# Splitting two key chunks on GpSimd instead of by ScalarE and TensorE, with x stored by chunks and a shorter warm-up, in an eight-core attention and FP6 feed-forward kernel

## What was changed

GpSimd gets the split of key chunks 2 and 3: ScalarE reads each projection once, as fp32, into `k_wide`, and GpSimd makes the three parts in SBUF with four operations. The products that took parts off PSUM go away for these two chunks. Chunk 1 and half of chunk 2 are projected in halves, between other products ahead of the first score step. `x` lies in DRAM as four contiguous chunks of 128 x 512 instead of one 128 x 2048 array. The warm-up has 9 zero products instead of 16, with 2 more behind the folds of keys and query, and the value fold and its copy come later. The order of the side work in the opening changes with it.

```diff
@@ -77,16 +77,17 @@
 TAIL = STEPS - 12
 
 
-WARM_UP = 16
+WARM_UP, WARM_KEPT = 9, 2
 END_FILLERS = 36
 
 
 R0, PVB = 2, 6
 RING_START, RING = (1, 0, 1, 0, 1, 0), (7, 1, 0)
 RING_END = (R0, R0 + 1)
-KEYS_BANK, QUERY_BANK, DOTS_BANK = 0, 1, R0 + 1
+KEYS_BANK, QUERY_BANK, DOTS_BANK, VALUE_BANK = 0, 1, R0 + 1, 7
 FIRST_BANKS, FIRST_Q_BANK, Q_BANK = (0, 1), 4, 5
-KEY_BANKS, FIRST_KEY_BANKS = (None, 7, 6, 7), (6, R0)
+KEY_BANKS, FIRST_KEY_BANKS = (None, 7, 6, 6), (6, R0)
+WIDE = (2, 3)
 
 
 F_DOWN, F_K, F_V = 0, P, 2 * P
@@ -113,8 +114,8 @@
 QUANT_STEPS = 13
 
 
-OPENING_SIDE = (("query", 1), ("keys", (1, 0)), ("keys", (0, 1)), ("keys", (0, 2)), ("keys", (1, 1)), ("keys", (0, 3)),
-                ("value", 0), ("keys", (1, 2)), ("keys", (1, 3)), ("value", 1), ("second", 0), ("value", 2))
+OPENING_SIDE = (("keys", (1, 0)), ("query", 1), ("keys", (0, 1)), ("keys", (0, 2)), ("keys", (1, 1)), ("value", 0),
+                ("keys", (0, 3)), ("keys", (1, 2)), ("keys", (1, 3)), ("value", 1), ("second", 0), ("value", 2))
 SIDE = {18: ("value", 3), 21: ("turn", ROT), 23: ("turn", TURN), 27: ("turn", LATENT), 54: ("turned_query", 0)}
 
 
@@ -215,6 +216,8 @@
         q_bf = sb("q_bf", [P, NPART, SQ], BF16)
         k_bf = sb("k_bf", [P, NPART, S], BF16)
         rotated = sb("rotated", [P, 3, CH])
+        k_wide = sb("k_wide", [P, len(WIDE), CH])
+        k_rest = sb("k_rest", [P, CH])
         turned = sb("turned", [P, CH])
         turned_rest = sb("turned_rest", [P, CH])
         turned_bf = sb("turned_bf", [P, NPART, CH], BF16)
@@ -262,6 +265,7 @@
         k_full = [sem(f"k_full{c}") for c in range(NC)]
         k_part = [sem(f"k_part{c}") for c in range(NC)]
         k_half, k_half_full = sem("k_half"), sem("k_half_full")
+        k_wide_set, k_rest_set = sem("k_wide_set"), sem("k_rest_set")
         first_full, first_half_full, first_q_full = sem("first_full"), sem("first_half_full"), sem("first_q_full")
         first_set, first_half_set, first_q_set = sem("first_set"), sem("first_half_set"), sem("first_q_set")
         ring_full, ring_read = sem("ring_full"), sem("ring_read")
@@ -334,10 +338,11 @@
             @block.sync
             def _(sp):
                 sp.dma_start(w_first_sb[:], w_first).then_inc(w_first_loaded, 16)
-                sp.dma_start(x_sb[:, chunk(0)], xT[:, chunk(0)]).then_inc(x_loaded[0], 16)
+                sp.dma_start(x_sb[:, chunk(0)], xT[0]).then_inc(x_loaded[0], 16)
                 sp.dma_start(sel_sb[QUICK_ROWS], sel[QUICK_ROWS]).then_inc(sel_loaded, 16)
-                sp.dma_start(x_sb[:, chunk(1)], xT[:, chunk(1)]).then_inc(x_loaded[1], 16)
-                sp.dma_start(x_sb[:, 2 * CH:], xT[:, 2 * CH:]).then_inc(x_loaded[2], 16)
+                sp.dma_start(x_sb[:, chunk(1)], xT[1]).then_inc(x_loaded[1], 16)
+                sp.dma_start(x_sb[:, 2 * CH:].rearrange("p (c s) -> p c s", s=CH),
+                             xT[2:].rearrange("c p s -> p c s")).then_inc(x_loaded[2], 16)
                 for g in range(2):
                     sp.dma_start(KS[max_rows(g), QUICK:NP, :],
                                  ones_rows.unsqueeze(1).to_broadcast([NPART, NP - QUICK, S])).then_inc(ones_loaded, 16)
@@ -421,6 +426,13 @@
 
                 def project_keys(c):
                     pe.matmul(bank(KEY_BANKS[c]), w_keys[:], x_sb[:, chunk(c)], start=True, stop=True).then_inc(k_full[c], 1)
+
+                def project_half(c, h):
+                    mm = pe.matmul(bank(KEY_BANKS[c])[:, first_half(h)], w_keys[:],
+                                   x_sb[:, c * CH + h * CH // 2:c * CH + (h + 1) * CH // 2], start=h == 0, stop=True,
+                                   skip_group_check=True)
+                    if h == 1:
+                        mm.then_inc(k_full[c], 1)
 
                 def project_first(h):
                     pe.matmul(bank(FIRST_KEY_BANKS[h])[:, 0:CH // 2], w_keys[:], x_sb[:, first_half(h)], start=True,
@@ -529,27 +541,32 @@
                 fold(QUERY_BANK, 1, F_V, P, start=False).then_inc(query_folded, 1)
                 dots(0, 1, F_K, stop=False)
                 dots(0, 1, F_V, start=False).then_inc(dots_full, 1)
-                fold(Q_BANK, 0, F_V, P).then_inc(value_folded, 1)
+                for _ in range(WARM_KEPT):
+                    zero_product(KEY_BANKS[1])
 
                 pe.wait_ge(x_loaded[0], 16)
                 pe.wait_ge(keys_w, 1)
                 for h in range(2):
                     project_first(h)
                 pe.wait_ge(query_w, 1)
-                pe.wait_ge(value_w, 1)
                 pe.matmul(bank(Q_BANK)[:, 0:SQ], w_query[:], x_sb[:, 0:SQ], start=True, stop=True).then_inc(q_full, 1)
+                fold(VALUE_BANK, 0, F_V, P).then_inc(value_folded, 1)
                 for part in range(NPART - 1):
                     for h in range(2):
                         less_first(h, part)
                     less_query(part)
+                pe.wait_ge(x_loaded[1], 16)
+                pe.wait_ge(value_w, 1)
+                project_half(1, 0)
                 pe.wait_ge(sel_zeroed, 1)
                 pe.wait_ge(sel_loaded, 16)
                 for h in range(2):
                     first_rows(h)
                 pe.wait_ge(q_part, NPART)
                 query_rows(FIRST_Q_BANK, 0).then_inc(first_q_full, 1)
-                pe.wait_ge(x_loaded[1], 16)
-                project_keys(1)
+                project_half(1, 1)
+                pe.wait_ge(x_loaded[2], 16)
+                project_half(2, 0)
 
                 def max_fill(t, g):
                     unit, kc, qt = max_at(t)
@@ -652,39 +669,34 @@
 
                 def opening_work(i):
                     if i == 0:
-                        side("query", 1)
+                        project_half(2, 1)
+                        side("keys", (1, 0))
                         less_keys(1, 0)
                     elif i == 1:
-                        side("keys", (1, 0))
+                        side("query", 1)
                         less_keys(1, 1)
-                        pe.wait_ge(x_loaded[2], 16)
-                        project_keys(2)
                     elif i == 2:
                         side("keys", (0, 1))
-                        less_keys(2, 0)
                     elif i == 3:
+                        pe.wait_ge(k_wide_set, 1)
                         project_keys(3)
                     elif i == 4:
-                        less_keys(2, 1)
+                        side("keys", (0, 2))
                     elif i == 5:
-                        side("keys", (0, 2))
-                        less_keys(3, 0)
+                        side("keys", (1, 1))
                     elif i == 6:
-                        less_keys(3, 1)
-                    elif i == 7:
-                        side("keys", (1, 1))
+                        side("value", 0)
+                    elif i == 8:
                         side("keys", (0, 3))
                     elif i == 9:
-                        side("value", 0)
+                        side("keys", (1, 2))
                     elif i == 10:
-                        side("keys", (1, 2))
+                        side("keys", (1, 3))
                     elif i == 11:
-                        side("keys", (1, 3))
+                        side("value", 1)
                     elif i == 12:
-                        side("value", 1)
+                        side("second", 0)
                     elif i == 13:
-                        side("second", 0)
-                    elif i == 14:
                         side("value", 2)
 
                 def both_fills(t):
@@ -707,7 +719,7 @@
                                 mm.then_inc(r_full, 1)
                         exp_fill(j, g, 1, b)
                     if j == 0:
-                        pe.wait_ge(k_part[2], NPART)
+                        pe.wait_ge(k_wide_set, len(WIDE))
                         zero_product(PVB)
                     if j >= 2:
                         product_v(j - 2)
@@ -755,8 +767,6 @@
                 act.activation(negr[:], zeros[:], ACT.Exp)
                 act.wait_ge(query_folded, 1)
                 act.copy(w_query[:], bank(QUERY_BANK)[:, 0:P]).then_inc(query_w, 1)
-                act.wait_ge(value_folded, 1)
-                act.copy(w_value[:], bank(Q_BANK)[:, 0:P]).then_inc(value_w, 1)
 
                 def key_part(c, part):
 
@@ -764,6 +774,11 @@
                     cols, b = (first_half(0), FIRST_KEY_BANKS[0]) if c == 0 else (chunk(c), KEY_BANKS[c])
                     act.activation(k_bf[:, part, cols], bank(b)[:, 0:cols.stop - cols.start], ACT.Identity,
                                    bias=biases[:, 0:1]).then_inc(k_part[c], 1)
+
+                def wide_keys(n):
+                    act.wait_ge(k_full[WIDE[n]], 1)
+                    act.activation(k_wide[:, n, :], bank(KEY_BANKS[WIDE[n]]), ACT.Identity,
+                                   bias=biases[:, 0:1]).then_inc(k_wide_set, 1)
 
                 def key_rows(dst, src):
```

(36 more changed lines are left out.)

## The program it belongs to

```python
ct_q = x @ Wd_q_w + Wd_q_b                      # 128 -> 64
query = heads(ct_q @ Wu_q_w + Wu_q_b) + heads(_rope(ct_q @ Wq_r_w + Wq_r_b, cos, sin))
ct_kv = x @ Wd_kv_w + Wd_kv_b                   # 128 -> 64
key = heads(ct_kv @ Wu_k_w + Wu_k_b) + heads(_rope(x @ Wk_r_w + Wk_r_b, cos, sin))
value = heads(ct_kv @ Wu_v_w + Wu_v_b)
attn = jax.nn.softmax(jnp.einsum('bhqd,bhkd->bhqk', query, key) / scale, axis=-1)   # 16 heads of 8
out = jnp.einsum('bhqk,bhkd->bhqd', attn, value)                                    # then @ Wo_w + Wo_b
x = _layernorm(x + attention(x))
x = _layernorm(x + (mx_quantize(x) @ mx_quantize(weight).T + bias))                 # x is 2048 x 128
```

## Where the time went without the edit

| what | value |
|---|---|
| time, median of 3 | 131.57 us (131.48 to 132.47) |
| profiled execution | 131.34 us, span 129.5 us on the slowest core, 128.4 us on the fastest |
| granted TensorE clock by core | 0.991 to 0.999 |
| TensorE busy | 115.5 us, 89% |
| VectorE busy | 104.6 us, 81% |
| ScalarE busy | 91.7 us, 71% |
| GpSimd busy | 34.7 us, 27% |
| the 64 row maxima, VectorE L897 | 74.9 us, 1,215 ns each, idle before them 8.4 us |
| key parts, ScalarE L765 | 12 reads, 7.4 us |

### Profiler output for the unedited kernel

How to read it: one execution, slowest core, us unless ns; L and a number is a source line. 1 busy time by engine, 2 the same in 40 slices (tenths; PEclk the granted TensorE clock), 3 DMA queues, 4 the chain that set the end, 5 groups by cost and what they waited for, 6 DMA issues and landing times.

```text
span 129.5 us, 3118 instructions; the slowest of 8 cores (128.4 to 129.5 us)
## 1 busy us (share of the span) xinstructions
PE 115.5 (89%) x1161; PEld 49.8 (38%) x1162; DVE 104.6 (81%) x186; ACT 91.7 (71%) x180; POOL 34.7 (27%) x109
## 2 busy tenths in 40 slices
PE   6968996899969998998998998999999989989950
PEld 2454422356635323333333333333434333544430
DVE  4028768799999885799899989997999895949963
ACT  4035686744297889899999999999999998761020
POOL 7300000002543027844862502601650010102000
PEclk9999999999999999999999999999999999999996
DMA  4893442226999720000003400000000000000001
GB/s 113 103 330 108 131 122 83 69 89 170 183 151 117 140 72 8 0 3 5 0 1 65 120 1 5 0 0 0 5 3 0 5 0 0 5 0 0 3 0 41
DMA packets 4260, 7.28 MB, mean 56 GB/s; under 512 B 738, under 2 KB 2930, under 8 KB 4150
## 3 DMA queue, kind: packets, MB, share of 16 engines
q1 hardware_dynamic: 4246, 7.09, 24.4%
HBM read 5.65 MB, written 1.43 MB: 55 GB/s over the span
## 4 chain that ended last, share of the span: by engine, by line
PE 58%; DVE 17%; ACT 10%; DMA 5%; issue 5%; POOL 2%; SPq 0%; DVEq 0%; POOLq 0%; ACTq 0%
PE ps L605 15%; DVE pmax L897 13%; PE ps L588 9%; PE ps L557 8%; PE ps L407 6%; ACT probs L800 6%; DMA x_sb<-xT 5%; PE ps L451 4%; PE ps L503 3%; PE ps L423 2%; PE ps L510 2%; ACT k_bf L765 1%; PE ps L618 1%; ACT outT L805 1%; ACT KS L769 1%
## 5 line engine op out<-in xcount | busy, mean ns | idle before, releaser
L897 DVE TENSOR_REDUCE pmax<-ps 128x2 f32<-128x1024 f32 x64 | 74.9, 1215 | 8.4 <-PE ps L557 8.2
L800 ACT ACTIVATE probs<-ps 128x512 f32<-128x512 f32 x128 | 67.7, 610 | 4.1 <-PE ps L588 4.0
L605 PE MATMUL ps<-probs,VS 128*9 128x256 f32 x512 | 38.3, 381 | 2.1 <-ACT outT L805 2.1
L588 PE MATMUL ps<-QS,KS 51*128 51x256 bf16 x256 | 34.1, 272 | 2.3 <-DVE pmax L897 1.1
L557 PE MATMUL ps<-KS,QS 51*128 51x512 bf16 x128 | 33.9, 383 | 1.2 <-ACT KS L769 0.6
L588 PEld LDWEIGHTS ps<-QS,KS 51*128 51x128 bf16 x256 | 13.6, 94 | 28.1 <-DVE pmax L897 13.2
L1130 POOL TENSOR_TENSOR mparts<-negm,zeros 128x4 bf16<-128x4 f32 x7 | 1.5, 215 | 53.3 <-DVE negm L904 53.3
L605 PEld LDWEIGHTS ps<-probs,VS 128*9 128x9 f32 x512 | 8.5, 88 | 15.8 <-ACT probs L800 9.1
L1144 POOL COPY QS<-mrows 3x64 bf16<-3x64 bf16 x56 | 12.9, 230 | 6.2 <-DVE mrows L911 3.3
L407 PE MATMUL ps<-warm 128*128 128x512 bf16 x53 | 13.6, 415 | 1.0 <-DVE warm L864 1.0
L557 PEld LDWEIGHTS ps<-KS,QS 51*128 51x128 bf16 x128 | 9.9, 93 | 9.5 <-ACT KS L769 3.6
(11 more groups left out here) (135 smaller groups left out, 95.7 us busy)
## 6 DMA issues: line engine op xcount, KB each, us to landing
k_parts<-k_bf SPq DMA_DIRECT2D x8, 120.0 KB
late_sb<-w_late SPq DMA_DIRECT2D x1, 579.5 KB, 11.4
KS<-k_parts SPq DMA_DIRECT2D x6, 96.0 KB
KS<-k_parts SPq DMA_DIRECT2D x2, 288.0 KB
x_sb<-xT SPq DMA_DIRECT2D x2, 256.0 KB, 7.1
x_sb<-xT SPq DMA_DIRECT2D x1, 512.0 KB, 8.0
tab_sb<-tables SPq DMA_DIRECT2D x1, 512.0 KB, 12.9
KS<-k_parts SPq DMA_DIRECT2D x2, 192.0 KB
```

The source lines that it names most:

```text
L588: mm = pe.matmul(bank(b)[:, half * SQ:(half + 1) * SQ], KS[rows, unit, kb * P:(kb + 1) * P], QS[rows, unit, :], start=True, stop=True)
L605: mm = pe.matmul(ps[tile * QUAD:tile * QUAD + VW, PVB, 0:SQ], VS[:, 2 * pairs + half, 2 * unit + g, :], probs[:, j % PROBS, g, half * SQ:( ...
L800: act.activation(probs[:, j % PROBS, g, :], bank(b), ACT.Exp, scale=INV_TEMP).then_inc(ring_read, 1)
L897: dve.tensor_reduce(pmax[:, unit % 2, 2 * qt:2 * qt + 2, kc], ps[:, b:b + 2, :], AX.X, ALU.max).then_inc(r_used, 1)
```

## Forecast, written ahead of the run

Where the change acts, x's arrival and then VectorE's row maxima, back to back except for late keys, were taken as the bounds. 131.57 - 0.5 (start) - 1.1 (waits) = 129.97, say 130.0 us, range 128.7 to 131.6.

## Timing with the edit

Change in run time: +1.4%.

The kernel got slower: 134.05 us median of 4 runs (133.35 to 134.73) against 132.02 us before (4 runs), a ratio of 1.0141 with a 95% interval of 1.0076 to 1.0206. The prediction of 130.0 us, range 128.7 to 131.6, was wrong in direction. Beside the experiments the kernel before was run 38 times more, with medians of 131.60 and 131.62 us for two sets of 19; the ratios of the experiments are against these. The profiled execution took 133.35 us.

What follows compares the result with a forecast made beforehand.

Steps and rivals of the forecast that it cites:

- an earlier start: Start of the kernel: contiguous x chunks land sooner, so the first projection starts earlier; 0.5 us, possible 0 to 1.2.
- two waits closed in the opening: Opening: VectorE's waits of 0.83 and 0.50 us for late key rows close; 1.3 us, of which 1.1 counted.
- the steps from 16 on are busy on three engines: Behind the opening: three engines are busy, so a gain ahead should carry to the end; no size of its own.
- an expected 3.9: Opening, on idle GpSimd: splitting a key chunk costs about 3.9 us, some 0.3 us of it hand-over.
- x arrives last: Start: key weights ready at 6.96 us, projection at 8.19 when x lands; shorter warm-up alone gains nothing.
- The slower way that was named: Start: TensorE idles over 2 us, falls to slow pace; with late GpSimd split 133.0 us; slower by over 1% 0.13.

Runs made afterwards that it cites:

- run 38: Not a label but a count: the kernel before, unchanged, run 38 times more beside the experiments; medians 131.60 and 131.62 us for two sets of 19.
- the new start alone: Kernel before with x by chunks in DRAM, 9 zero products ahead of the folds and 2 behind, all else as it was: 131.85 us, ratio 0.9990.

## Review

### Why the prediction was wrong

The prediction was 130.0 us, with 0.5 us gained by an earlier start and 1.1 by two waits closed in the opening; measured were 134.05 us.

**The main cause is the granted clock of TensorE at the end of the opening.** The new order of the side work (key rows, value projections and second weights, which TensorE makes between the score fills of the first 16 steps) ends one score step earlier. TensorE then idles 1.11 us at step 16, waiting for VectorE, and on five of eight cores of the profile, 2 to 3 us behind that wait, the granted clock falls from 1.00 to 0.50, from 2.4 to 1.2 GHz. This dip lies between 34 and 42 us and costs these cores 1.4 to 1.6 us each; over four executions 20 of 32 cores had it. With four zero products (products of zeros, there only to keep TensorE busy) in that gap and nothing else changed, the kernel took 132.07 us instead of 134.05, and 3 of 80 cores were left with the dip. With the same gap made in the kernel before it took 134.24 us instead of 131.6, and each execution's slowest core had the dip; 0.7 us of this is the move of the work itself. The loss shows in the time of the chip where the dip meets a late start of the same core (below): in the profiled execution the four cores with the dip alone ended at 128.5 to 129.4 us, no later than the slowest core before (129.5), and the one with both at 131.5.

Point by point:

- That the steps from 16 on are busy on three engines, and so a gain ahead of them carries to the end: this is the step that failed. The seam between the opening and those steps is not busy: VectorE bounds there, and the side work done a step earlier leaves TensorE idle for 1.11 us. The prediction had no term for this time, as if idle time off the critical path were free. Here it was not, as the clock fell behind it. Even without the dip the gain did not carry whole: core 3 is 1.5 us ahead at unit 0's maxima (28.72 us against 30.25) and 0.9 at the last unit's (98.34 against 99.20). What the dip costs lies behind the gap, not in it: VectorE runs on through the 1.11 us and starves some 5 us later, when TensorE's products take twice as long.
- That two waits of VectorE close, for 1.1 us: they closed. From the first row maximum to the one of unit 0 a core without the dip needs 15.84 us instead of 16.86, a gain of 1.0. The split cost GpSimd 3.75 us a chunk, against an expected 3.9. But the same change puts half projections ahead of the first fill: from first projection to first fill it is 5.72 us instead of 5.23, 0.5 lost, which the sum did not have. Unit 2 to unit 3 takes 12.33 to 12.56 us instead of 12.13, and the last unit 0.2 us more. From the first projection to the last unit's maxima both kernels need some 91.5 us on core 3 (91.61, before 91.47): the split with its new order gained nothing. Why the later units lose time was not tried and stays open; with the new start alone five of eight cores also needed 12.29 to 12.61 us from unit 2 to unit 3, but none lost anything at the last unit.
- That x arrives last, so that the shorter warm-up gains nothing by itself and the layout 0.5 us: this was read from one core. There the projection waited 0.98 us for x, but on five of the eight cores it started right behind the folds, with no wait for x. With x landing sooner (4.9 us after its issue instead of 7.1) and the folds earlier, most cores start projecting at 5.8 to 6.8 us instead of 7.1 to 8.2. The layout alone, apart from the warm-up, was not tried. So the start gained about 1.0 us on a typical core, twice the forecast, and it is the whole lead of the cores without dip or late start (128.0 to 128.2 us against 129.1).
- The slower way that was named, TensorE waiting over 2 us for x and falling back to its slow pace at the start, for 133.0 us, came true in its effect on one core of the profile, as a second cause, but not in its mechanism. It was given too little weight. That core does not wait for x: the 9 warm-up products end at 5.0 us with TensorE still slow, it stays slow through the folds, and the projection takes 1.91 us instead of 1.03; the first maximum is 2.1 us late. With 16 warm-up products in place of 9 no core of the two profiles started slowly. With the gap filled, such a core set the time in eight of ten executions, and the two without one took 130.15 and 130.59 us, the forecast of 130.0 nearly. With the new start alone on the kernel before the time was 131.85 us, no change (0.9990).
- What an average over cores hides: the metric is the slowest of eight. With the gap filled, 26 of 80 cores ended at 129.9 us or later, and eight of ten executions paid for it, while a gain counts only when all cores have it.

The Trainium skill, page "TensorE: Matmul & The Clock Gate", section "What's actually happening", says that "the default state is throttled, and activity releases the throttle", and that the same kernel leaves the slow state after a different number of products from run to run. The traces agree: the first warm-up products start 0.40 to 0.43 us apart on every core, the later ones of the sixteen 0.22 us, and the sixteen of the kernel before together take 5.16 us on one core and 6.28 us on another of the same execution.

### What to carry to other kernels

Before work is taken off TensorE or moved forward, look for the place where it will then wait, and at the granted clock behind that place, on every core; idle time of an engine off the critical path is free only if its clock stays. Zero products in such a gap cost next to nothing where the engine waits anyway (the next fill came at 33.21 us instead of 33.17), and brought back 2.0 us here. On several cores, forecast the slowest one: read start times and clocks of all of them, not only of the page's core, and ask how often the worst case of one core shows up among eight.

### What was not expected of the hardware

- The granted clock fell to 0.50 without a long pause: on one core TensorE was busy 3.07 of the 5 us up to the fall, with two waits of 1.11 and 0.71 us. With the new start alone one core fell behind waits of 0.37 and 0.73 us, waits that the kernel before has on all cores, with 3 dips in 304. Of cores with the same work some fell and some did not (20 of 32).
- A dip could last twice as long: with 16 warm-up products one core stayed at or near 0.50 from 37 to 44 us and lost 2.85 us instead of 1.5.
- The same gap in the kernel before, which starts later, brought the dip on 4 of 32 cores only, while in the changed kernel it was 20 of 32. The later start alone is not the reason, as the changed kernel with sixteen warm-up products starts as late and had 22 of 32. There the gap ends at 33.7 to 35.3 us, in the kernel before at 34.6 to 36.0. Whether this or another part of the change counts is open; no run varied the time of the gap alone.
- At the start the granted clock reads 1.00 while products of 512 columns are 0.43 us apart instead of 0.22. There only durations tell the pace.
